# Attention's output product as three passes of high and low parts, with own buffers and a new order for the last two batches

**Profiler page.** How to read it: one execution, slowest core, us unless ns; L and a number is a source line. 1 busy time by engine, 2 the same in 40 slices (tenths; PEclk the granted TensorE clock), 3 DMA queues, 4 the chain that set the end, 5 groups by cost and what they waited for, 6 DMA issues and landing times.

```text
span 599.3 us, 14164 instructions
## 1 busy us (share of the span) xinstructions
PE 568.7 (95%) x4334; PEld 337.0 (56%) x4334; DVE 412.6 (69%) x768; ACT 452.3 (75%) x591; POOL 261.1 (44%) x483
## 2 busy tenths in 40 slices
PE   9868989799999999999999999999999999999992
PEld 4424545455565666555565656555566656655571
DVE  7976887858576756749575756748575756748484
ACT  6669998678787887878787887878787878878440
POOL 1323594244453544444443544445444544536340
PEclk9879999999999999999999999999999999999997
DMA  3962136646364565646363655646364645646233
GB/s 117 339 211 107 30 132 182 178 124 137 123 169 134 163 173 161 178 126 169 104 167 122 177 154 162 177 134 179 102 158 119 179 146 164 175 143 128 58 77 54
DMA packets 119591, 87.35 MB, mean 146 GB/s; under 512 B 77776, under 2 KB 88400, under 8 KB 118992
## 3 DMA queue, kind: packets, MB, share of 16 engines
q1 hardware_dynamic: 118512, 86.93, 51.4%
q10 hardware_dynamic: 1056, 0.13, 0.1%
HBM read 27.14 MB, written 9.57 MB: 61 GB/s over the span
## 4 chain that ended last, share of the span: by engine, by line
PE 77%; DVE 7%; ACT 6%; issue 6%; DMA 1%; SPq 1%; POOL 0%; ACTq 0%; DVEq 0%; POOLq 0%
PE ps_av L1258 24%; PE ps_s L1230 15%; PE ps_x L1278 9%; PE ps_x L1210 9%; PE ps_x L1212 6%; PE ps_x L1211 6%; ACT wts L531 3%; PE ps_x L1283 3%; PE ps_x L1297 2%; PE ps_av L1175 2%; ACT sil L550 1%; DMA xnT<-in_x 1%; DVE hid_lo L869 1%; ACT raw_sums L538 1%; ACT xnT L498 1%
## 5 line engine op out<-in xcount | busy, mean ns | idle before, releaser
L531 ACT ACTIVATE wts<-ps_s 128x1024 f32<-128x1024 f32 x320 | 312.2, 1028 | 42.8 <-PE ps_s L1230 40.8
L436 POOL TENSOR_SCALAR_AFFINE_SELECT wts<-wts 128x256 f32<-128x256 f32 x256 | 131.2, 536 | 140.2 <-ACT wts L531 138.6
L1258 PE MATMUL ps_av<-wts,v_padded 128*10 128x512 f32 (+3 forms) x2048 | 151.5, 437 | 0.9 <-ACT raw_sums L538 0.8
L1230 PE MATMUL ps_s<-q_stack,k_stack 64*128 64x512 f32 (+3 forms) x1024 | 124.6, 349 | 5.9 <-ACT wts L531 3.7
L1230 PEld LDWEIGHTS ps_s<-q_stack,k_stack 64*128 64x128 f32 x1024 | 79.2, 186 | 73.8 <-issue 45.0
L432 POOL TENSOR_SCALAR_AFFINE_SELECT wts<-wts 128x256 f32<-128x256 f32 x128 | 60.7, 475 | 129.9 <-ACT wts L531 127.6
L1258 PEld LDWEIGHTS ps_av<-wts,v_padded 128*10 128x10 f32 x2048 | 50.7, 92 | 87.6 <-issue 80.9
L538 ACT ACTIVATE raw_sums<-ps_av 128x512 f32<-128x512 f32 x64 | 38.3, 598 | 54.1 <-PE ps_av L1258 53.8
L846 DVE TENSOR_TENSOR sil<-sil,chosen 128x512 f32<-128x512 f32 x56 | 43.6, 778 | 46.8 <-ACT sil L550 45.6
L1210 PE MATMUL ps_x<-xa_hi,w_hi 128*128 128x512 f32 x157 | 69.2, 441 | 1.4 <-DVE sil L859 0.9
L429 POOL TENSOR_SCALAR_AFFINE_SELECT wts<-wts 128x512 f32<-128x512 f32 x64 | 47.3, 739 | 34.6 <-ACT wts L531 32.2
(11 more groups left out here) (190 smaller groups left out, 702.2 us busy)
## 6 DMA issues: line engine op xcount, KB each, us to landing
q_stack<-qk_parts SPq DMA_DIRECT2D x96, 256.0 KB, 2.8
k_stack<-qk_parts SPq DMA_DIRECT2D x96, 256.0 KB, 2.8
chosen<-choices SPq DMA_DIRECT2D x30, 256.0 KB, 4.1
sums<-raw_sums SPq DMA_DIRECT2D x64, 72.0 KB
xres<-in_x SPq DMA_DIRECT2D x64, 64.0 KB, 2.8
out<-y SPq DMA_DIRECT2D x62, 64.0 KB, 1.9
num<-sums SPq DMA_DIRECT2D x15, 256.0 KB, 3.4
rec<-recip SPq DMA_DIRECT2D x15, 256.0 KB, 3.6
```

Source lines behind the costliest of these rows:

```text
L436: nc.gpsimd.affine_select(out=v, in_=v, pattern=[[0, 2], [1, P]], **keep).then_inc(masked, 1)
L531: nc.scalar.activation(wts[:, g % 2, j, :], ps_s[:, u % 2, :], ACT.Square, bias=1.0, scale=0.25).then_inc(squares_ready, 1)
L1230: last = nc.tensor.matmul(ps_s[:, u % 2, a * S + lo:a * S + lo + S - key * P], k_st[rows, 2 * g + k, key * P:(key + 1) * P], q_st[rows, 2 ...
L1258: last = nc.tensor.matmul(ps_av[32 * j:32 * j + VCOLS, key * P:S], vp[:, key, g * GROUP + j, :], w, start=(n == 0), stop=(n == 3))
```

**Starting point.**

| | before |
|---|---|
| median of 3 runs | 601.61 us (600.69 to 601.96) |
| profiled execution, its time | 601.06 us |
| profiled execution, its span | 599.3 us |
| PE busy | 568.7 us (95%) |
| PE weight load busy | 337.0 us (56%) |
| VectorE busy | 412.6 us (69%) |
| ScalarE busy | 452.3 us (75%) |
| GpSimd busy | 261.1 us (44%) |
| mean granted PE clock | 0.986 of full speed |
| chain that ended last | PE 77%, VectorE 7%, ScalarE 6%, issue 6%, DMA 1% |

**Task.**

```python
x = x + attention(xn) + ffn(xn)

# attention: 16 heads, feature map phi(q) = [1, q/2, q (x) q / (sqrt(2)*4)]
qk    = tril(phi(q) @ phi(k).T)          # per head, 512 x 512
out   = (qk @ v) / (denom + 1e-9)        # heads of width 8, 128 in all
return out @ Wo                          # 128 x 128

# ffn: 8 experts of width 64, top 2 of a sigmoid router, plus a shared one of width 128
y = silu(xf @ gate_e.T) * (xf @ up_e.T) @ down_e.T
out = out + where(selected_e, y * wmean_e, 0)
```

**Modification.**

- `w_o` is split once into `wo_hi` and `wo_lo` by VectorE, after it landed in unused columns of `xv`.
- After `attended`, VectorE writes the high and the low part of `att` into the buffers of the batch's first hidden tile, once PE has used that tile (`first_down`). In the tail ScalarE writes the high parts.
- `attention_out` runs three fp32r passes, and waits for the low part.
- The last batch's result and residual rows have buffers of their own, the two halves of `sil`; its residual rows are loaded ahead of its reciprocal's round trip, and its result no longer waits for the stores of the batch before.
- In the tail `attention_out(a)` moves behind `up(b, 4)`, `numerator(b)` and `attended(b)` move forward, and `result(a)` moves behind the last low part, `parts(b, 4)`.

```diff
--- before.py
+++ after.py
@@ -84,7 +84,8 @@
         k_st = sb("k_stack", [P, HEAD_PAIRS, S], fp32r)
         qk_parts = sb("qk_parts", [P, 2 * NOCT, PARTS, S], fp32r)
         w_hi, w_lo = sb("w_hi", [P, WCOLS], fp32r), sb("w_lo", [P, WCOLS], fp32r)
-        wv_s, wo_s = sb("wv", [P, H * DV]), sb("wo", [P, D])
+        wv_s = sb("wv", [P, H * DV])
+        wo_hi, wo_lo = sb("wo_hi", [P, D], fp32r), sb("wo_lo", [P, D], fp32r)
         wd_hi, wd_lo = sb("wd_hi", [P, TILES, D], fp32r), sb("wd_lo", [P, TILES, D], fp32r)
         wr_s, bias_s = sb("wr", [P, VW]), sb("route_bias_s", [P, 1])
         xa_hi, xa_lo = sb("xa_hi", [P, S], fp32r), sb("xa_lo", [P, S], fp32r)
@@ -151,6 +152,9 @@
         scores_e, route_step, per_e_ready, wmean_ps, wd_ready = (sem(n) for n in (
             "scores_e", "route_step", "per_e_ready", "wmean_ps", "wd_ready"))
         wd_in, wd_hi_ready, wd_lo_ready = (sem(n) for n in ("wd_in", "wd_hi_ready", "wd_lo_ready"))
+        wo_hi_ready, wo_lo_ready, att_hi_ready, att_lo_ready = (sem(n) for n in (
+            "wo_hi_ready", "wo_lo_ready", "att_hi_ready", "att_lo_ready"))
+        first_down = sem("first_down")
         hid_hi_ready, hid_lo_ready, y_turned, late_chosen_in = (sem(n) for n in (
             "hid_hi_ready", "hid_lo_ready", "y_turned", "late_chosen_in"))
         consts, const_step, w_split, w_split_hi, sel_ready = (sem(n) for n in (
@@ -206,6 +210,22 @@
 
         last_den_in, last_num_in, last_recip_out, last_rec_in = (sem(n) for n in (
             "last_den_in", "last_num_in", "last_recip_out", "last_rec_in"))
+        last_xres_in = sem("last_xres_in")
+
+        def att_of(b):
+            return last_att if very_last(b) else att[:]
+
+        def att_hi_of(b):
+            return hi_of(b, 0)
+
+        def att_lo_of(b):
+            return lo_of(b, 0)
+
+        def y_of(b):
+            return sil[:, 0, :] if very_last(b) else y[:]
+
+        def xres_of(b):
+            return sil[:, 1, :] if very_last(b) else xres[:]
 
         def very_last(b):
             return isinstance(b, int) and b == NB - 1
@@ -317,7 +337,7 @@
                                  raw[32 * j:32 * j + DV + 1]).then_inc(sums_out, 16)
                 if one:
                     sp.dma_start(xv[:, 0:D], w_down[:, TILES - 1]).then_inc(wd_in, 16)
-                    sp.dma_start(wo_s[:], w_o).then_inc(late_in, 16)
+                    sp.dma_start(xv[:, D:2 * D], w_o).then_inc(late_in, 16)
                 if experts:
                     if isinstance(i, int) and i == NB:
                         sums_in(NB - 1)
@@ -337,11 +357,11 @@
                     sp.wait_ge(xt_ready, NB)
                     sp.dma_start(wd_raw, w_down[:, 0:TILES - 1]).then_inc(wd_in, 16)
                 if isinstance(i, int) and i == NB:
+                    residual(NB - 1)
                     reciprocal_round(NB - 1)
                 if experts:
                     result_out(f, PIECES)
                 if isinstance(i, int) and i == NB:
-                    residual(NB - 1)
                     result_out(NB - 1, PIECES // 2)
 
             def sums_in(f):
@@ -373,17 +393,20 @@
                     last_rec_in if last else rec_in, 16)
 
             def residual(f):
-                if not isinstance(f, int) or f > 0:
+                if very_last(f):
+                    sp.wait_ge(hid_lo_ready, LAST[0] * TILES)
+                elif not isinstance(f, int) or f > 0:
                     sp.wait_ge(y_ready, f)
                     sp.sem_inc(turns, 1)
                 for c in range(PIECES):
-                    sp.dma_start(rows_of_piece(xres, c), piece_of(x, f, c)).then_inc(xres_in, 16)
+                    sp.dma_start(rows_of_piece(xres_of(f), c), piece_of(x, f, c)).then_inc(
+                        last_xres_in if very_last(f) else xres_in, 16)
 
             def result_out(f, pieces):
                 sp.wait_ge(y_ready, f + 1)
                 sp.sem_inc(turns, 1)
                 for c in range(pieces):
-                    sp.dma_start(piece_of(out, f, c), rows_of_piece(y, c)).then_inc(y_out, 16)
+                    sp.dma_start(piece_of(out, f, c), rows_of_piece(y_of(f), c)).then_inc(y_out, 16)
 
             sp.wait_ge(stacks_zero, 2)
             stacks(0, 0)
@@ -637,6 +660,12 @@
             def choices_out():
                 act.wait_ge(selT_ps, 1)
                 nc.scalar.activation(selT[:].rearrange("p q n -> p (q n)"), ps_x[2][:], ACT.Copy).then_inc(selT_ready, 1)
+
+            def attended_hi(b):
+
+                act.wait_ge(att_ready, b + 1)
+                act.wait_ge(first_down, b + 1)
+                nc.scalar.activation(att_hi_of(b), att_of(b), ACT.Copy).then_inc(att_hi_ready, 1)
 
             def hidden_hi(b, j):
 
@@ -705,17 +734,19 @@
                 silu(b, 0)
                 hidden_hi(a, 4)
                 silu(b, 1)
+                attended_hi(a)
                 hidden_hi(b, 0)
                 silu(b, 2)
                 hidden_hi(b, 1)
                 silu(b, 3)
                 hidden_hi(b, 2)
                 silu(b, 4)
+                attended_hi(b)
                 hidden_hi(b, 3)
                 hidden_hi(b, 4)
                 act.wait_ge(y_ready, NB)
                 for c in range(PIECES // 2, PIECES):
-                    nc.scalar.dma_start(piece_of(out, NB - 1, c), rows_of_piece(y, c)).then_inc(y_out, 16)
+                    nc.scalar.dma_start(piece_of(out, NB - 1, c), rows_of_piece(y_of(NB - 1), c)).then_inc(y_out, 16)
 
             def iteration(i, experts, project):
                 for k in range(SECTIONS):
@@ -953,11 +984,16 @@
                 dve.wait_ge(wd_hi_ready, 1)
                 nc.vector.tensor_tensor(wd_lo[:, TILES - 1, :], xv[:, 0:D], wd_hi[:, TILES - 1, :].bitcast(fp32),
                                         ALU.subtract).then_inc(wd_lo_ready, 1)
+                dve.wait_ge(late_in, 16)
+                nc.vector.tensor_scalar(wo_hi[:], xv[:, D:2 * D], 1.0, None, ALU.mult).then_inc(wo_hi_ready, 1)
+                dve.wait_ge(wo_hi_ready, 1)
+                nc.vector.tensor_tensor(wo_lo[:], xv[:, D:2 * D], wo_hi[:].bitcast(fp32),
+                                        ALU.subtract).then_inc(wo_lo_ready, 1)
                 dve.wait_ge(wd_lo_ready, 1)
+                dve.wait_ge(wo_lo_ready, 1)
 
             def weigh_down():
 
-                dve.wait_ge(late_in, 16)
                 dve.wait_ge(wd_in, 16 * 2)
                 for t in range(TILES - 1):
                     nc.vector.tensor_scalar(wd_hi[:, t, :], wd_raw[:, t, :], wcol[:, t:t + 1], None,
@@ -1086,6 +1122,7 @@
                     qk_lo(n, 2)
                     qk_lo(n, 3)
                 attended(f)
+                att_parts(f)
                 if project:
                     copy_xv(n)
                 result(f)
@@ -1111,17 +1148,30 @@
                 landed(f, rec_in, last_rec_in)
                 if not (isinstance(f, int) and f in (0, NB - 1)):
                     dve.wait_ge(out_ps, f)
-                to, by = (last_att, last_rec) if very_last(f) else (att[:], rec[:])
-                nc.vector.tensor_tensor(to, cum_of(f), by, ALU.mult).then_inc(att_ready, 1)
+                by = last_rec if very_last(f) else rec[:]
+                nc.vector.tensor_tensor(att_of(f), cum_of(f), by, ALU.mult).then_inc(att_ready, 1)
+
+            def att_parts(f):
+
+                dve.wait_ge(first_down, f + 1)
+                if not is_last(f):
+                    dve.wait_ge(att_ready, f + 1)
+                    nc.vector.tensor_scalar(att_hi_of(f), att_of(f), 1.0, None, ALU.mult).then_inc(att_hi_ready, 1)
+                dve.wait_ge(att_hi_ready, f + 1)
+                nc.vector.tensor_tensor(att_lo_of(f), att_of(f), att_hi_of(f).bitcast(fp32),
+                                        ALU.subtract).then_inc(att_lo_ready, 1)
 
             def result(f):
                 dve.wait_ge(out_ps, f + 1)
-                if not isinstance(f, int) or f > 0:
+                if not (isinstance(f, int) and f in (0, NB - 1)):
                     dve.wait_ge(y_out, f * (16 * PIECES))
-                nc.vector.transpose(y[:], out_bank(f)).then_inc(y_turned, 1)
-                dve.wait_ge(xres_in, f * (16 * PIECES) + 16 * PIECES)
+                nc.vector.transpose(y_of(f), out_bank(f)).then_inc(y_turned, 1)
+                if very_last(f):
+                    dve.wait_ge(last_xres_in, 16 * PIECES)
+                else:
+                    dve.wait_ge(xres_in, f * (16 * PIECES) + 16 * PIECES)
                 dve.wait_ge(y_turned, f + 1)
-                nc.vector.tensor_tensor(y[:], y[:], xres[:], ALU.add).then_inc(y_ready, 1)
+                nc.vector.tensor_tensor(y_of(f), y_of(f), xres_of(f), ALU.add).then_inc(y_ready, 1)
 
             def last_experts():
 
@@ -1144,17 +1194,19 @@
                 attended(a)
                 product(b, 0)
                 product(b, 1)
+                att_parts(a)
                 parts(b, 0)
+                numerator(b)
```

(31 more changed lines are left out.)

**Outcome.** The edit saved 0.9% of the run time.

| | before | changed |
|---|---|---|
| median | 601.96 us (600.69 to 605.15, 9 runs) | 595.82 us (595.51 to 599.57, 9 runs) |
| ratio to before | | 0.991 (95% interval 0.989 to 0.994) |
| profiled execution, its time | 601.06 us | 595.82 us |
| its span | 599.3 us | 594.1 us |
| PE busy | 568.7 us | 566.9 us |

A second set of runs of the changed kernel, on its own share of chip time, gave 595.92 us against 603.19 us, ratio 0.988 (0.985 to 0.991). The gain is thus 6.1 us in the first set, 7.3 in the second and 5.2 between the two profiled spans: single executions of either kernel scatter by some microseconds, so the parts of the sum are read from stretches of the traces.

A forecast was written before the change was run, and what follows sets the result against it. PE was taken to bound the middle, VectorE's list and then two transfers the tail. Gains of 2.5 us in the middle and 4.5 in the tail, 7 us in all, gave 594.6 us, range 592.0 to 598.0.

The forecast's parts named there:

- The product in the middle: Middle iterations: three passes take 0.83 us instead of 1.06, gaining 0.15 to 0.23 us each, 2 to 3 us over 14.
- the extra operations of VectorE: Middle: two more VectorE operations, at most 0.7 us each, end by 390.5, before PE arrives at 391.46, so cost nothing.
- The strongest rival of the forecast: Middle: VectorE's extra 1.1 us delays operands PE needs, 0.6 us an iteration or 9 us, giving 607 us; slower 0.03.
- The two waits at the end: Tail: own buffer saves the last turn's 2.0 us wait; early residual rows save 1.5 us before the last addition.
- the new order of the tail: Tail: moving `result(a)` takes 1.4 us from before the last low part, one new adds 0.6; PE ends 1 to 1.5 sooner.
- meeting stores: Tail: `result(a)` now runs ahead of `result(b)`, both batches' stores meet, which may return 0.5 us.

**Why the prediction was right, and which term of it was too large.**

Predicted were 594.6 us, in a range of 592.0 to 598.0, and faster; measured were 595.82 us, 6.1 below the 601.96 of before. The main cause is the pair of waits at the very end that own buffers removed: the kernel before with the own buffers alone took 598.02 us against 601.44, 3.4 us less, and its stretch from the last scan (the last batch's running sum on VectorE, the same operation in all kernels) to the end went from 26.70 to 23.26 us. The second is the output product in three passes: with one float32 product put back into the changed kernel, 13 iterations take 432.97 us instead of 430.81.

PE at the end of the kernel before (timeline), which point 4 rests on:

```profile
587.27 0.50 PE L1278 MATMUL ps_s<-qk_parts,wd_hi 128*128 128x512 f32 x1 [0.83 <-DVE qk_parts L869]
588.07 1.02 PE L1572 MATMUL ps_s<-raw_sums,wo 128*128 128x512 f32 x2
589.29 0.50 PE L1576 MATMUL ps_s<-xa_hi,wd_hi 128*128 128x512 f32 x1 [0.20 <-DVE xa_lo L869]
```

1. The product in the middle, forecast at 0.15 to 0.23 us an iteration (its own steps give 0.13 to 0.23) and 2.5 us in all, was right. PE bounds these iterations, and the product's stretch fell from 1.06 to 0.90 us; the iterations are 33.37 us apart instead of 33.54. That is 2.16 us over 13 iterations and 0.14 before the last scan, 2.3 in all. In the tail of the changed kernel with the float32 product put back, that product and one fp32r pass behind it hold PE for 1.09 us; less the 0.23 us of a pass it is 0.86 us, against 0.70 for three passes. The page "FP8 and Floating Point Precision" of the Trainium skill, section TensorE Precision Notes, says that a true float32 product makes four passes through the array. At the trace's 0.234 us from one pass to the next, four would be 0.94 us, an estimate from that page; the trace shows 0.86, a little less.

2. That the extra operations of VectorE cost nothing in the middle was right. Its busy time rose by 26 us, but in the middle iteration that was read the low part is complete at 388.81 and PE arrives at 389.85. The strongest rival of the forecast, a loss of 0.6 us in each iteration, did not come (over 14 iterations it would have been 8.4 us; the forecast had 9).

3. The two waits at the end, forecast at 2.0 and 1.5 us, were right: 3.5 forecast, 3.44 measured with own buffers alone.

4. The term that missed is the new order of the tail. The forecast was that moving the last-but-one batch's result (0.72 + 0.69 us) behind the last low part (the low part of the last batch's last hidden tile, `parts(b, 4)`) brings PE's end forward by 1 to 1.5 us, with at most 0.5 given back by meeting stores. With the two waits these terms give 4.0 to 4.5 us, and the sum took the upper end. Measured from the last scan to the end, the kernel before takes 26.70 us, with own buffers alone 23.26, with the new order but one float32 product 22.95, and the changed kernel at full clock 23.25. The order is worth 0.3 us, and the three passes take that back; one execution stands behind each figure, and two of the changed kernel place the last low part 0.15 us apart. The tail gave 3.45 us where 4.5 were forecast. There are four reasons, read from rows.
   - PE hardly waited for the last low part. In the kernel before, PE starts the fourth expert product when that tile's low part is there (a pause of 0.83 us), then works without a pause through it and the float32 product, and stands only 0.20 us for the last low part (the rows above). The moved result stood behind the fourth low part and ahead of the last, so taking it away could give PE those 0.20 us and the slower start after a pause (0.34 us to the next pass instead of 0.23), not 1.4. The new order with one float32 product bears this out: the last low part starts 1.28 us sooner after the last scan, and PE's end comes 0.50 us sooner (17.15 instead of 17.65). In the changed kernel it comes 0.45 us sooner (17.20).
   - The fourth low part, which does bound PE, came no sooner: 14.11 us after the last scan instead of 13.94. The last one starts 0.64 us sooner (15.31 instead of 15.95), although 1.42 us of results left the list ahead of it and a pause of 1.66 us was filled. Two low parts of `att` came in at 0.60 each, where the forecast counted one. In the filled pause `parts(b, 0)` and `numerator(b)` run beside the last two masks, GpSimd's multiplications of the hidden tiles by the choice of experts, and take 1.66 us each, 1.0 more than the same kind of operation alone (0.68). Before, only `parts(b, 1)` met a mask, with 1.32 us. That accounts for 0.6 of the 0.64 us: 1.66, 1.42 and 0.64 off the list, 1.20 and 1.96 onto it. The slower rows overlap the masks in both kernels; that they slow each other is the reading of these rows, and no run took the masks away. Partly restoring the old order left the last low part where it was (15.43 against 15.46 and 15.31 us), since another wait, 0.62 us for ScalarE, took the place of what it saved.
   - The moved result is still ahead of the last one. At full clock VectorE turns and adds batch 14 from 586.76 to 588.26 and turns batch 15 from 588.18, back to back, while PE ends at 588.05. This cost only some 0.1 us, but it is a second bound: had PE ended 1 us sooner, VectorE's list would still have held the last turn where it was. The last addition is complete 18.84 us after the last scan, 0.37 sooner than with own buffers alone (19.21).
   - Those 0.37 us were lost again at the stores. SyncE issues the four stores of batch 14 in 1.96 us, and its stores of batch 15 begin 0.74 us after their data is there, so that the end comes 4.41 us after the last addition instead of 4.05. The other traces go the same way: where the begin is 0.09 us after the data it is 4.05 us to the end (own buffers alone), with 0.25 us it is 4.25 (one float32 product), and with 0.73 to 0.74 us it is 4.43 to 4.49 (the kernel with part of the old order, and twice the one with the filled pause).

5. The forecast did not have the clock, and the runs do not tie it to the change. In the first profiled execution the granted clock fell to 0.5, the level of 1.2 GHz, at about 585.6 us, after pauses of 0.15, 1.43 and 0.23 us on PE; the last six matmuls were 0.43 us apart instead of 0.23, which cost PE 1.26 us. That tail was 0.84 us longer than the one at full clock; 0.15 us of it was there before the clock fell, which leaves 0.7 to the clock, an estimate from these rows. The same kernel profiled again, with the same pause of 1.43 us, kept the full clock, and so did the kernel whose pause was filled with unused matmuls, both times, and two kernels with pauses of 1.34 and 1.55 us. The times of the filled and the unfilled kernel on the same chip are 595.78 and 595.92 us. How often the clock falls in the timed runs is not known from one fall in two profiles, and why it fell in that one stays open. The Trainium skill's page "TensorE: Matmul & The Clock Gate", section What's actually happening, says that the point at which the clock changes varies from run to run because the hardware's measuring of activity does not start with the kernel; that two executions of one kernel differ here agrees with it.

The sum, from the two traces: 2.3 us from the product, 2.6 from the tail (3.45 at full clock, less the 0.84 of that execution) and 0.3 at the start make the 5.2 us between the spans. The start is scatter: in two executions of the changed kernel itself the first output product came at 122.94 and 123.79 us. At full clock product and tail together gave 5.75 us where 7 were forecast, and 1.05 of the missing 1.25 are the tail's.

How GpSimd and VectorE meet agrees with the Trainium skill's page "SBUF — State Buffer", section Who interferes with whom: it describes the port pair that the two share as held by one instruction at a time, also for a VectorE operation with two SBUF inputs. In the trace of the kernel before an operation with one PSUM input keeps its 0.68 us beside a mask of 1.18 us, and in the changed kernel those with two SBUF inputs take up to 1.66.

**What to carry to other kernels.**

Look at the last microseconds of a kernel for buffers that are shared with the batch before and loads that could start earlier: two such waits were worth more here than a saving in each of the iterations, 3.4 us against 2.3. Before counting what an earlier operand gives, read how long the engine that needs it really stands for it, here 0.20 us, and what holds that engine just before. Moving an operation that an engine must still do before the end only moves its cost if that engine has no pause left behind the new place; add up the list of that engine to its end, and then the queue that issues the stores. A pause that is to be filled should be checked for what the neighbouring engine does in it, and a clock that falls in one profiled execution should be looked for in a second one before it is blamed on the kernel.

**What the runs showed of the hardware.**

- A float32 product of 512 columns takes 0.86 us where three fp32r passes take 0.70, both in a row of fp32r passes; in the middle of the kernel, between score products and the product with the values, it is 1.06 against 0.90.
- VectorE's operation on two SBUF operands of 512 columns takes 0.68 us and, beside a GpSimd multiplication, up to 1.66; GpSimd's last two masks take 3.0 to 3.1 us together instead of 2.58 with the gap between them.
- The granted clock of PE fell in one execution of a kernel and not in the next, after the same pause of 1.43 us; the fall cost 1.26 us on PE and about 0.7 us, an estimate, on the kernel.
- Four stores of 64 KB take SyncE 1.96 us to issue, and what it has to issue behind them waits for that: the stores of the last batch began 0.73 to 0.74 us after their data in four executions.
